# Attention products grouped by four key blocks, with values of two heads in column halves and softmax sums in column strips

## What was changed

The 65th column of ones goes. Four key blocks form a batch, and each slot holds scores and at most one other kind: values of a batch (slots 1 mod 4, from slot 5), sums of a batch (slots 3 mod 4, from slot 7), projection pieces (even slots). The values of the two heads are written to rows 0 to 63 and 64 to 127 of one PSUM tile O, each by 64 columns of the array. The sums are products of E with 128x32 ones into a second PSUM tile R: four strips of 32 columns, for two heads and for even and odd key blocks. A product with zeros starts the odd strips of a pair's first chunk, where odd blocks do not cover all columns. The two strips of a head are added after their way through DRAM. VectorE copies O and R, [128, 512] each, once a chunk, and normalises both heads in one product. The key projections of B are spread over all pairs (two units a pair) instead of four units in every second. The memsets of the ones column in the two stages that make the values go, and their copies become plain.

```diff
-W1 = HD + 1
 PAIRS = HEADS // 2
 RING = 8
-UNS = 5
+UNS = 6
 STEPS = [(j, qc, kb) for j in range(PAIRS) for qc in range(NCH) for kb in range(4 * qc + 4)]
 PER = 40
-LAG = 3
+BATCH = 4
...
                 self.units.append(("q", j, c))
-                if not rope or j % 2 == 0:
-                    self.units.append(("k", j // 2 if rope else j, c))
+                if not rope:
+                    self.units.append(("k", j, c))
+                elif c % 2 == 1 and (j + 1) // 2 < PAIRS // 2:
+                    self.units.append(("k", (j + 1) // 2, 2 * ((j + 1) % 2) + c // 2))
...
-                slot = (j - 1) * PER + i * (PER - 4) // len(parts)
+                slot = (j - 1) * PER + 2 * (i * (PER // 2 - 2) // len(parts))
...
+    def values(self, slot):
+        a = slot - 5
+        return a if a >= 0 and a % BATCH == 0 and a < len(STEPS) else None
...
+    def sums(self, slot):
+        a = slot - 7
+        return a if a >= 0 and a % BATCH == 0 and a < len(STEPS) else None
...
-        un = [K.sb(es, f"{tag}_un{i}", [W1, 2 * CH], F32) for i in range(UNS)]
-        rb = [K.sb(es, f"{tag}_rb{i}", [HD, 2 * CH], F32) for i in range(2)]
-        rc = K.sb(es, tag + "_rc", [128, 32], F32)
+        un = [K.sb(es, f"{tag}_un{i}", [128, CH], F32) for i in range(UNS)]
+        sm = [K.sb(es, f"{tag}_sm{i}", [128, CH], F32) for i in range(2)]
+        rb = [K.sb(es, f"{tag}_rb{i}", [128, CH], F32) for i in range(2)]
+        rc = [K.sb(es, f"{tag}_rc{i}", [128, 32], F32) for i in range(2)]
+        ones = K.sb(es, tag + "_ones", [128, 32], BF16)
+        zeros = K.sb(es, tag + "_zeros", [128, 32], BF16)
...
-        O = [K.ps(es, f"{tag}_O{i}", [128, CH]) for i in range(2)]
+        O = K.ps(es, f"{tag}_O", [128, CH])
+        R = K.ps(es, f"{tag}_R", [128, CH])
...
+                t.wait_ge(*one_set(2))
...
-                    for i in plan.values.get(n, ()):
-                        j, qc, kb = STEPS[i]
-                        it, c0 = j * NCH + qc, col_of(i)
-                        t.wait_ge(*ex_done(i + 1))
-                        if diagonal(i):
-                            t.wait_ge(*mask_done(DIAG[i + 1]))
-                        for hp in range(2):
-                            if kb == 0 and it > 0:
-                                t.wait_ge(*o_out(2 * it - 1 + hp))
-                            hb = (kb * nv + (2 * j + hp) // group) * W1
-                            mm = t.matmul(O[hp][0:W1, c0:CH], vaug[:, hb:hb + W1],
-                                          E[i % RING][:, hp * CH + c0:(hp + 1) * CH],
-                                          start=(kb == 0), stop=(kb == 4 * qc + 3))
+                    a = plan.values(n)
+                    if a is not None:
+                        j, qc, kb = STEPS[a]
+                        it, last = j * NCH + qc, 4 * qc + 3
+                        if kb == 0 and it > 0:
+                            t.wait_ge(*o_out(it))
+                        for i in range(a, a + BATCH):
+                            t.wait_ge(*ex_done(i + 1))
+                            if diagonal(i):
+                                t.wait_ge(*mask_done(DIAG[i + 1]))
+                            for hp in range(2):
+                                hb = ((kb + i - a) * nv + (2 * j + hp) // group) * HD
+                                c0 = col_of(i)
+                                mm = t.matmul(O[64 * hp:64 * hp + 64, c0:CH], vals[:, hb:hb + HD],
+                                              E[i % RING][:, hp * CH + c0:(hp + 1) * CH],
+                                              start=(kb + i - a == 0), stop=(kb + i - a == last),
+                                              tile_position=(0, 64 * hp))
                         mm.then_inc(av_done.h, 1)
+                    a = plan.sums(n)
+                    if a is not None:
+                        j, qc, kb = STEPS[a]
+                        it, last = j * NCH + qc, 4 * qc + 3
+                        if kb == 0 and it > 0:
+                            t.wait_ge(*r_out(it))
+                        if kb == 0 and qc == 0:
+                            for hp in range(2):
+                                t.matmul(R[64 + 32 * hp:96 + 32 * hp, :], zeros[:],
+                                         E[a % RING][:, hp * CH:(hp + 1) * CH],
+                                         start=True, stop=False, tile_position=(0, 64 + 32 * hp))
+                        for i in range(a, a + BATCH):
+                            r = (i - a) % 2
+                            c0 = col_of(i)
+                            for hp in range(2):
+                                p = 64 * r + 32 * hp
+                                mm = t.matmul(R[p:p + 32, c0:CH], ones[:], E[i % RING][:, hp * CH + c0:(hp + 1) * CH],
+                                              start=(kb + i - a < 2 and (r == 0 or qc > 0)),
+                                              stop=(kb + i - a >= last - 1), tile_position=(0, p))
+                        mm.then_inc(sum_done.h, 1)
...
-                        s.wait_ge(*av_done(n - RING + 1))
+                        s.wait_ge(*sum_done((n - RING) // BATCH + 1))
...
-                    v.wait_ge(*rb_ld[it % 2](it // 2 + 1))
-                    for hp in range(2):
-                        v.tensor_tensor(out=attn_o[64 * hp:64 * hp + HD, j * T + qc * CH:j * T + (qc + 1) * CH],
-                                        in0=un[it % UNS][0:HD, hp * CH:(hp + 1) * CH],
-                                        in1=rb[it % 2][:, hp * CH:(hp + 1) * CH],
-                                        op=ALU.mult).then_inc(norm_done.h, 1)
+                    v.wait_ge(*rb_ld[it % 2](2 * (it // 2 + 1)))
+                    v.tensor_tensor(out=attn_o[:, j * T + qc * CH:j * T + (qc + 1) * CH],
+                                    in0=un[it % UNS][:], in1=rb[it % 2][:], op=ALU.mult).then_inc(norm_done.h, 1)
...
-                    for it in plan.iterations(n - 1):
-                        v.wait_ge(*av_done(ends(it)))
+                    a = plan.values(n - 1)
+                    if a is not None and ends(a) is not None:
+                        it = ends(a)
+                        v.wait_ge(*av_done(batches_until(it)))
                         if it >= UNS:
-                            v.wait_ge(*norm_done(2 * (it - UNS) + 2))
-                        for hp in range(2):
-                            v.tensor_copy(out=un[it % UNS][:, hp * CH:(hp + 1) * CH],
-                                          in_=O[hp][0:W1, :]).then_inc(o_out.h, 1)
+                            v.wait_ge(*norm_done(it - UNS + 1))
+                        v.tensor_copy(out=un[it % UNS][:], in_=O[:]).then_inc(o_out.h, 1)
+                    a = plan.sums(n - 1)
+                    if a is not None and ends(a) is not None:
+                        it = ends(a)
+                        v.wait_ge(*sum_done(batches_until(it)))
+                        if it >= 2:
+                            v.wait_ge(*s_st[it % 2](2 * (it // 2)))
+                        v.tensor_copy(out=sm[it % 2][:], in_=R[:]).then_inc(r_out.h, 1)
...
-                        if off == 9:
+                        if off == 10:
...
-                        v.tensor_copy(out=vaug[:, i * HEADS * W1:(i + 1) * HEADS * W1].rearrange(
-                                          "p (h w) -> p h w", w=W1)[:, :, 0:HD],
-                                      in_=pv[i % 2][:].rearrange("p (h w) -> p h w", w=HD)).then_inc(v_out.h, 1)
+                        v.tensor_copy(out=vals[:, i * D:(i + 1) * D], in_=pv[i % 2][:]).then_inc(v_out.h, 1)
```

More of the change, by code:

```diff
@@ L222, in __init__ @@
         self.of_pair[0] = 0
[L223 to L229, removed]
+        self.last = len(STEPS) + BATCH
+    def values(self, slot):
[4 more added lines that the diff above has]
+        return a if a >= 0 and a % BATCH == 0 and a < len(STEPS) else None
     def ended(self, slot, rope_part):
@@ L233, in ended, with ends, batches_until @@
         return [u for u, m in self.pieces.get(slot, []) if m == want]
[L235 to L240, removed]
+def ends(a):
+    j, qc, kb = STEPS[a]
+    return j * NCH + qc if kb == 4 * qc else None
+def batches_until(it):
     j, qc = it // NCH, it % NCH
-    return j * PER + (4, 12, 24, 40)[qc]
+    return (j * PER + (4, 12, 24, 40)[qc]) // BATCH
 def diagonal(n):
@@ L259, in col_of, with stage_attend @@
     return max(0, kb - qc * 4) * 128
-def stage_attend(K, tag, U, wq, wk, wk_cols, qb, kb_, vaug, nv, attn_o, sums, rcps, rope=None, loads=()):
+def stage_attend(K, tag, U, wq, wk, wk_cols, qb, kb_, vals, nv, attn_o, sums, rcps, rope=None, loads=()):
     nc = K.nc
@@ L281, in stage_attend @@
         S = [K.ps(es, f"{tag}_S{i}", [128, 2 * CH]) for i in range(2)]
-        O = [K.ps(es, f"{tag}_O{i}", [128, CH]) for i in range(2)]
+        O = K.ps(es, f"{tag}_O", [128, CH])
+        R = K.ps(es, f"{tag}_R", [128, CH])
         pp = [K.ps(es, f"{tag}_pp{i}", [128, CH]) for i in range(2)]
```

(88 more changed lines are left out.)

## The program it belongs to

```
q, k, v = (proj(q_heads), proj(k_heads), proj(v_heads))
scores = jnp.einsum('bhqd,bhkd->bhqk', q, k) * scale
scores = jnp.where(causal[None, None], scores, -inf)
probs = softmax(scores, axis=-1)
out = jnp.einsum('bhqk,bhkd->bqhd', probs, v)
```

## Where the time went without the edit

| | |
|---|---|
| median of 3 runs | 4025.04 us (4023.07 to 4029.44) |
| profiled execution, its span (slowest core, 3) | 4031.6 us |
| spans of the eight cores | 3950.1 to 4031.6 us |
| PE, DVE, ACT, POOL busy over the span | 2655.0, 1314.2, 1338.1, 723.9 us |
| value products (L379), first to last | A: 137.3 to 487.3 us; B: 723.8 to 1076.6 us |
| value products, busy | A 168.5 us, B 169.3 us, 640 each |
| exponentials (L391), busy | A 277.0 us, B 275.7 us, 320 each |

### Its profile

The page is one execution under the profiler, slowest core; times in us unless marked ns, Lnnn a source line. Parts: engine busy times, 40 slices in busy tenths (PEclk is TensorE's granted clock), DMA queues, the critical chain, the costliest instruction groups (busy, mean ns, idle before and its releaser), DMA issues. The chain is left out here.

```text
span 4031.6 us, 41947 instructions; the slowest of 8 cores (3950.1 to 4031.6 us)
## 1 busy us (share of the span) xinstructions
PE 2655.0 (66%) x13472; PEld 1142.5 (28%) x13472; DVE 1314.2 (33%) x1939; ACT 1338.1 (33%) x1852; POOL 723.9 (18%) x637
## 2 busy tenths in 40 slices
PE   5999737899625329669489977302242424499999
PEld 2333213333112114234144433100010101233443
DVE  3344436455312201112012111476535345300111
ACT  3677625677512102112012211331332333322221
POOL 0000001333100514235245533000211110000000
PEclk9999968999867669889799988656676768699999
DMA  6100154100296494963942557520000003460111
GB/s 142 38 23 23 33 142 161 33 23 28 53 192 111 64 187 67 174 117 56 197 78 35 89 97 147 177 86 8 8 16 8 16 8 120 117 144 32 42 42 37
DMA packets 107937, 319.88 MB, mean 79 GB/s; under 512 B 51710, under 2 KB 52350, under 8 KB 96448
## 3 DMA queue, kind: packets, MB, share of 16 engines
q0 software_dynamic: 64000, 183.11, 25.3%
q1 hardware_dynamic: 43728, 134.07, 10.9%
HBM read 1176.96 MB, written 76.21 MB: 311 GB/s over the span
## 5 line engine op out<-in xcount | busy, mean ns | idle before, releaser
L1989 PE MATMUL C_pmm<-C_xk,C_wk 128*128 128x512 bf16 x256 | 76.9, 473 | 438.1 <-DMA C_wk<-c_wkT 438.1
L1514 PE MATMUL M_ps<-B_wsx,M_xT 128*128 128x512 bf16 x1280 | 298.8, 387 | 80.6 <-DMA B_wsx<-b_w,R_widx 77.2
L1582 DVE TENSOR_TENSOR M_gb<-M_sil,M_ps 128x512 bf16<-128x512 f32 x156 | 107.3, 688 | 695.4 <-PE M_ptg L1525 497.1
L1550 ACT ACTIVATE M_sil<-M_ps 128x512 f32<-128x512 f32 x156 | 93.2, 597 | 655.3 <-PE M_ps L1514 490.2
L391 ACT ACTIVATE B_E<-B_S 128x1024 bf16<-128x1024 f32 (+1 forms) x320 | 275.7, 898 | 79.1 <-PE B_S L349 74.4
L391 ACT ACTIVATE A_E<-A_S 128x1024 bf16<-128x1024 f32 (+1 forms) x320 | 277.0, 897 | 75.0 <-PE A_S L349 71.4
L1514 PE MATMUL M_ps<-B_wsy,M_xT 128*128 128x512 bf16 x1216 | 275.1, 379 | 0.0
L1840 PE MATMUL D_psi<-D_U,D_wi 128*128 128x512 bf16 x1024 | 245.1, 382 | 18.8 <-DMA D_wi<-d_wiT 18.8
L1856 PE MATMUL D_pso<-D_wo,D_inter 128*128 128x512 bf16 x1024 | 221.7, 379 | 0.0
L1556 ACT ACTIVATE M_gT<-M_ptg 128x512 bf16<-128x512 bf16 x156 | 93.1, 597 | 319.5 <-PE M_ptg L1525 315.8
L1514 PEld LDWEIGHTS M_ps<-B_wsx,M_xT 128*128 128x128 bf16 x1280 | 127.2, 100 | 240.2 <-issue 97.2
(11 more groups left out here) (296 smaller groups left out, 4359.5 us busy)
## 6 DMA issues: line engine op xcount, KB each, us to landing
xm<-J_x SPq DMA_DIRECT2D x48, 512.0 KB, 3.0
J_x<-xm SPq DMA_DIRECT2D x32, 512.0 KB, 5.3
H_x<-xin SPq DMA_DIRECT2D x16, 512.0 KB, 3.7
A_rb<-z_rcps SPq DMA_DIRECT2D x32, 256.0 KB, 3.8
J_x<-xin SPq DMA_DIRECT2D x16, 512.0 KB, 5.2
z_r<-J_ru SPq DMA_DIRECT2D x16, 512.0 KB, 2.7
B_rb<-z_rcps SPq DMA_DIRECT2D x32, 256.0 KB, 3.8
W_r<-z_r SPq DMA_DIRECT2D x16, 512.0 KB, 14.6
```

The lines of the kernel that those rows point to most:

```text
L1514: mm = t.matmul(ps[s % 2][:], xT[:, dt * 128:(dt + 1) * 128], ws[p][:, o:o + CH], start=(dt == 0), stop=(dt == NDT - 1))
L1550: s.activation(out=sil[:], in_=ps1[k % 2][:], func=AF.Silu).then_inc(sil_done.h, 1)
L1582: v.tensor_tensor(out=gb[s % 2][:], in0=sil[:], in1=ps3[s % 2][:], op=ALU.mult).then_inc(g_done.h, 1)
L1989: mm = t.matmul(pmm[c % 2][:], w[:, di * 128:(di + 1) * 128], src[:, di * T + c * CH:di * T + (c + 1) * CH], start=(di == 0), stop=(di == ...
```

## A guess before measuring

TensorE was taken to bound attention stage A, with more pairs of B near the exponentials. Some 25 us in A and some 20 in B gave 4025 - 45 = 3980, taken as 3984 us, range 3940 to 4032.

## On the chip

Faster: a run takes 1.2% less time than it did.

The changed kernel takes 3987.2 us, the median of six executions, against 4025.0 us before. Some executions, two of these six among them, had the cores of a die at a lower granted clock; without them the changed kernel takes 3966.6 to 3988.6 us (median 3979.2), and the ratio is 0.9884 with a 95% interval of 0.9859 to 0.9909. That is about 47 us or 1.2% less. The profiled execution of the changed kernel took 3966.6 us, its slowest core, 3, spans 3965.1 us.

What follows compares the result with a forecast made beforehand.

Steps and rivals of the forecast that it cites:

- stage A: First attention stage, 137 to 487 us, where TensorE bounds: some 25 us less forecast.
- B: Second attention stage, 723 to 1077 us, TensorE busy 36.4 to 38.7 of 40: some 20 us less forecast.
- The mechanism: Attention stages: column halves run together, so a full step's values cost 0.217 us instead of 0.43.
- each step of full width: Attention stages, a score pair and two value products: net 0.108 us less, 272 full steps' worth a stage, 29 us.
- The sums: Attention stages: new sums, four strips together, add 0.108 us to a full step.
- The changes of kind: TensorE switching between scores and other products: about 0.11 us each; grouping does not remove them.
- The last pair: End of A, no projections: step of about 0.87 us already under the full exponential of 1.02 us, returns nothing.
- the even spread of the key projections: In B: key projections spread evenly, counted among the helps behind some 20 us there.
- the rotation's waits: In B: the rotation waits stay; no size of their own, within some 20 us for B.
- near the time of the exponentials: In B: more pairs then stand near the exponentials' 276 us of busy time, limiting the gain to some 20 us.
- half of VectorE's copies and products: In B: half of VectorE's copies and products go, a help within some 20 us.
- The other side: Attention stages: column tiles run one after the other, values save nothing, time near 4220 us; slower given 0.16.

## Looking back

### Why the prediction was right

The forecast was 3984 us, 25 us from stage A and 20 from B. The median of all six executions is 3987.2 us, that of the four fastest 3979.2; on core 3 A gave 25.0 us and B 22.3. The mechanism was right. That the two sums came out so close is in part luck, as errors of opposite sign cancelled in each stage.

**Main cause.** The value products of the two heads of a pair, written to the two column halves of one output tile, stream at the same time. Eight of them, 512 columns each, take 0.98 us with the change of kind, where eight products of 65 columns, grouped in the same way, take 1.85 us. When the two heads' products were moved to different slots, the kernel took 4103.8 us, and a pair of heads 50.1 us instead of 41.2 to 41.9. About 1.1 us of these 8.6 are ten more changes of kind; the other 7.5 are twice the 3.8 us that the change had gained: the whole gain and more goes with the overlap.

**What bounds it.** That TensorE bounds A was right: busy 39.5 us or more of 40 before and after. The prediction reckoned 0.108 us less of TensorE's time for each step of full width, 34 such steps a pair, 3.7 us; a pair in the middle of A went from 45.3 to 41.5 us.

**The sums.** Expected at 0.108 us a full step, four strips together: eight take 0.54 - 0.11 = 0.43 us, 0.108 a step. Taking them out of the value products costs half of what it frees, as the halves save 0.217 us a step.

**The changes of kind.** That nearly every slot keeps its two, at 0.11 us each, was right. With batches of two, which add one in every second slot, a pair takes 2.8 us more. The Trainium skill (TensorEngine Tiling (Array Packing), Key Properties) says that a change of tiling mode drains the engine; the starts in the traces agree in so far as about 0.11 us goes at each such change.

**The last pair.** It has no projections, and the prediction let it return nothing, as its steps would already be shorter than a full exponential. That step missed. Between the last two inversions of A 35.7 to 36.9 us fell to 33.4 to 33.6 on seven cores (on core 3 only from 36.0 to 35.4), and what follows the last inversion fell from 13.7 to 11.0 us on core 3. The seven pairs with projections were reckoned at 3.7 us each, 26 in all; up to the last inversion but one, which takes them in, core 3 gave about 22, and the end of A made up for it. In B the last pair went from 38.2 to 34.0 us.

**B, where the prediction's step failed.** The prediction counted the even spread of the key projections as a help, let the rotation's waits stay as they were, and put more pairs near the time of the exponentials. With that spread undone alone, B took 348.8 us instead of 353.9 us on core 3, so the spread costs some 5 us there, and 4 to 13 us over the eight cores. The rotation's waits did not stay: TensorE waited 2.0 us in B for the rotation's multiplication before, 9.4 us after, and 0.9 us with the spread undone. The exponentials bind less than was feared: TensorE's waits for them rose only from 7.3 to 9.2 us, and ScalarE is busy 32 to 33 us of 40 there. A gain that the sum did not have is that TensorE had waited 7.6 us in B for the copies of the output tiles, and that this wait is gone. The gain came from the three pairs with many projections (48.1 to 48.5 us before, 42.2 to 43.4 after) and from the last two; the pairs between stayed at 43 us, as they took projections over. B gives 27.4 us without the spread and 22.3 with it, where 20 were forecast: its sum came out close because one term was too small and another had the wrong sign.

**VectorE.** The prediction let half of VectorE's copies and products go. Only the products halved, from 64 to 32 a stage (43.7 to 22.1 us in A); the copies stayed at 64, one each of the output tile and of the sums in place of two output tiles. In A little hung on it, as VectorE is busy 16 to 20 us of 40 there. In B VectorE now also stands 41.7 us for the broadcasts of the inverted sums, where it stood 20.8 us before.

**The other side.** It was feared that column tiles run one after the other. They don't: two halves ran together in the values (eight products in 0.98 us), four strips in the sums (eight in 0.54 us). The Trainium skill (TensorE: Matmul & The Clock Gate, Measured speedup vs the span model) gives 2.38 times for three column tiles; here four strips take a quarter of the time of four products, once the change of kind is taken off.

**What grouping does.** Grouping with 65 columns and no halves made the kernel slower, ratio 1.0098: a batch of 1.85 us leaves ScalarE without scores for 1.14 us, and TensorE then waits 27.3 us for exponentials in A. Halves with batches of two left A at 370.7 us. It takes both: halves make a batch of four short enough (0.98 us), and the batch of four keeps values and sums in slots of their own. How long a batch may be is not shown: nothing between 1.45 us, the longest with the products of one head ahead of the other's, and 1.85 us was tried.

### What to carry to other kernels

When a product uses at most 64 output columns and its neighbour is another head of the same shape, put the two into column halves of one tile, next to each other in the program; a column of ones that made the product one column too wide can become a strip product, which here took a quarter of a full product's time. Count the changes of kind before regrouping, and keep a group short against the work that its consumer has in hand (here 0.98 us did well and 1.85 us did not, with exponentials of 1.02 us). Before spreading work evenly, look at what its helpers on an in-order engine stand behind: a wait for a transfer there can be passed on to TensorE.

### What the runs showed of the hardware

TensorE does not always start products in the order of the program when they lie in different column halves. With head 0's four before head 1's four, head 1's first started with head 0's second in one diagonal batch, at 399.5 us, ahead of two that stand before it in the program. The Trainium skill (TensorE: Matmul & The Clock Gate, The mechanism) says that starts of products follow the program; in this trace they don't, and the measurement decides. How much of the overlap is kept differs from batch to batch: eight full products took 1.00 us in 13 of 33 batches, nearly as when the heads take turns (0.98), up to 1.45 us in the others, and 1.13 us in the mean, where one after the other they took 1.85 (with 65 columns each). A slot's distance, with a change of kind between, cost all of the overlap: four products of one head took 0.98 us by themselves.
